# One-core language tower: the first batch's order of tiles and loads, and the place of GpSimd's side work in each batch

## The chip, the cores and the metric

One core of a Trainium2 chip runs the whole program. The metric is the device time of one launch in microseconds (us); lower is better. Five engines work side by side, each on its own list of instructions: PE (TensorE, matrix products), DVE (VectorE), ACT (ScalarE), POOL (GpSimd) and SP (SyncE, which here only issues transfers). They wait for each other through semaphores. A transfer (DMA) is issued by SP or ACT and carried out by 16 DMA engines.

## The reference

For 8 sequences of 256 tokens with width 192 the program computes an embedding, an attention block with 12 heads of 64 and a feed-forward block:

```
h = tok_embedding(x) * sqrt(192) + positions
a = layernorm(h);  q, k, v = a @ qkv_w.T              # 12 heads of 64
s = (q @ k.T + q . (tab_kv[iv] + tab_kh[ih])) / 8     # relative keys, rows and columns of a 15-wide grid
p = softmax(s)
o = p @ v + p . (tab_vv[iv] + tab_vh[ih])             # relative values
h = h + o @ proj_w.T + proj_b
h = h + gelu(layernorm(h) @ in_w.T + in_b) @ out_w
```

The relative part of the scores is the product of each query with 17 + 15 window tables (a grid of 17 rows and 15 columns of tokens). All is float32; precision is kept by splitting a value in a rounded high part (`..._hi`, written by ACT) and the rest (`..._lo`, written by DVE or POOL).

## The kernel before, in words

The order on every engine is written out by hand. A batch is one sequence. Its work falls in *tiles*, each of which PE fills in one of four PSUM banks that are dealt out in turn, and ACT and DVE then empty: `x` (the normalised input, turned), `q` (3 tiles, queries), `k` (3, keys), `a` (4, relative keys by grid row), `b` (3, relative keys by grid column), `v` (4, values), and behind the heads `r0, c0, r1, c1` (relative values) and `o` (projection). A tile can only be filled when the tile four places earlier in the deal has been moved out of its bank.

A batch runs 12 steps, one for each head. At even steps PE makes the scores of two heads (L1043), DVE their maxima (L863), ACT the exponentials (L699), DVE the reciprocals of the sums (`invert_sums`, L868), POOL scales the probabilities (`scale`, L537, one for each head, in the order of heads), PE turns them (`turn_p`, L1053, two steps behind), ACT and DVE split them (L708, L186 `PT_lo`), and PE multiplies with the values (`values`, L1066 to L1068, three steps behind). `plan` deals the tiles of the next batch and of the one before to these steps. At step 3 DVE normalises the input of the batch after next (`normalise`, `hn`, L838); this happens in batches 0 to 5.

The relative keys take a way of their own. ACT empties `a` tiles into `a_stage` and `b` tiles into `b_stage`; `place_rows` (8 transfers, L406) and `place_columns` (4 transfers, L414) bring them into `rel_whole`, over all four groups of 32 partitions; POOL then splits them in three thirds (`place_rel`, L504 and L186, two instructions of 128x512 each), and copies the queries out of their near layout in three thirds (`copy_q`, L515, two casts each). Scores of heads 0 to 3 need the first third of both, and so on. `rel_ready` counts the thirds.

In front of batch 0 the tiles of batch 0 are made in ten steps of `FIRST_FRONT` without any heads to hide behind, while the inputs still arrive: the weights come in six chunks (`raw`, each split by ACT in `split` and by POOL), and the window tables of the keys (`key_raw`, split to `key_hi`, `key_lo`) in four transfers, onto a tile that POOL has zeroed first. POOL's `COPY_Q, PLACE_REL = (3, 7, 10), (8, 9, 11)` names the heads behind whose scaling its thirds for the next batch stand.

## Time and profile before

| | |
|---|---|
| time, median of 3 runs | 520.98 us (520.51 to 522.43) |
| time of the profiled execution | 523.22 us |
| its span, first to last instruction | 521.4 us |
| PE busy | 479.7 us, 92% of the span |
| DVE busy | 379.6 us, 73% |
| ACT busy | 342.2 us, 66% |
| POOL busy | 239.0 us, 46% |
| mean granted TensorE clock | 0.98 of full speed |

Busy time is the time in which an engine has an instruction under way; its share is over the whole span, so it hides that some stretches have other limits. The profiled execution lasted 1.8 us longer than its span (523.22 against 521.4), which lies before the first and behind the last instruction. Times in the trace are from the start of the span.

### The profile page before, as it was taken

Reading aid. Unit: us, or ns where it says so; the run is one execution under the profiler, and the core shown is the slowest. Engines: PE = TensorE matmul, PEld = TensorE weight load, DVE = VectorE, ACT = ScalarE, POOL = GpSimd, SP = SyncE. Lnnn points to the kernel's source line nnn. Section 1 sums busy time; section 2 is a strip of 40 time slices with the busy share of each in tenths; the row PEclk is TensorE's granted clock in tenths of the full one; section 3 lists DMA queues with packets and bytes.
Section 4 is the critical chain, followed back from the end, with each engine's and each line's share of the span. In section 5 each row is a group of like instructions: output and inputs, shape, how many; then the busy total and the mean of one; then the engine's idle time right before and its main releaser. Section 6 shows DMA issues by size and latency. Waiting matters only on the chain.

```text
span 521.4 us, 11973 instructions
## 1 busy us (share of the span) xinstructions
PE 479.7 (92%) x4448; PEld 449.4 (86%) x4448; DVE 379.6 (73%) x956; ACT 342.2 (66%) x926; POOL 239.0 (46%) x225
## 2 busy tenths in 40 slices
PE   4976898999999999999999999999998898799996
PEld 4966787988998999889988998899997787799996
DVE  5576657888888888888888887978798798632220
ACT  3546686787677858785877678777876767343431
POOL 3867645734744383448335742665366452000000
PEclk9999898999999999999999999999999899799999
DMA  8743021004000400120022002200223000000000
GB/s 216 126 74 107 1 39 25 3 1 62 1 3 1 62 1 3 16 47 2 2 32 31 2 3 33 30 1 2 35 30 106 1 3 1 0 16 16 31 31 31
DMA packets 14163, 15.99 MB, mean 31 GB/s; under 512 B 7581, under 2 KB 11876, under 8 KB 13892
## 3 DMA queue, kind: packets, MB, share of 16 engines
q1 hardware_dynamic: 13842, 14.80, 14.3%
q8 instruction: 36, 0.59, 0.5%
q10 hardware_dynamic: 264, 0.43, 0.5%
q14 instruction: 21, 0.17, 0.1%
HBM read 7.36 MB, written 2.36 MB: 19 GB/s over the span
## 4 chain that ended last, share of the span: by engine, by line
PE 48%; DVE 26%; ACT 13%; issue 7%; POOL 2%; DMA 2%; ACTq 1%; SPq 0%; DVEq 0%; POOLq 0%
PE bank L1024 13%; ACT P L699 6%; PE bank L1209 6%; PE bank L1150 6%; PE bank L1053 5%; DVE negmax L863 5%; DVE OT L665 4%; PE bank L1043 4%; PE bank L1079 4%; DVE PT_lo L186 4%; PE bank L1073 3%; DVE hn L838 3%; PE bank L1066 2%; DVE k_lo L186 2%; DVE WT L186 2%
## 5 line engine op out<-in xcount | busy, mean ns | idle before, releaser
L537 POOL TENSOR_TENSOR P<-P,rden 128x512 f32<-128x512 f32 x96 | 99.2, 1043 | 176.6 <-DVE rden L868 176.6
L699 ACT ACTIVATE P<-bank,negmax 128x256 f32<-128x256 f32 x192 | 89.3, 471 | 17.9 <-DVE negmax L863 16.5
L708 ACT ACTIVATE PT_hi<-bank 128x512 fp32r<-128x512 f32 x96 | 57.4, 598 | 56.9 <-PE bank L1053 56.7
L665 DVE TENSOR_TENSOR OT<-bank,OT 64x225 f32<-64x225 f32 (+2 forms) x224 | 84.7, 378 | 5.4 <-PE bank L1073 0.5
L1053 PE MATMUL bank<-ident,P 128*128 128x128 f32 x384 | 62.6, 286 | 16.8 <-DVE PT_lo L186 14.0
L186 DVE TENSOR_TENSOR PT_lo<-bank,PT_hi 128x512 fp32r<-128x512 f32 x96 | 65.2, 679 | 11.0 <-ACT PT_hi L708 10.7
L1053 PEld LDWEIGHTS bank<-ident,P 128*128 128x128 f32 x384 | 41.8, 143 | 29.0 <-issue 16.8
L863 DVE TENSOR_REDUCE negmax<-bank 128x2 f32<-128x512 f32 x96 | 61.5, 682 | 6.0 <-PE bank L1043 5.9
L1066 PE MATMUL bank<-PT_hi,V_hi 128*128 128x256 f32 x192 | 61.7, 321 | 3.0 <-ACT OT L717 1.1
L1024 PE MATMUL bank<-x_hi,wa_hi 128*128 128x256 f32 x192 | 56.0, 301 | 3.3 <-DVE x_lo L186 3.3
L1073 PE MATMUL bank<-WT,val_sb 96*64 96x90 f32 (+1 forms) x528 | 54.9, 257 | 0.4
L1068 PE MATMUL bank<-PT_lo,V_hi 128*128 128x256 f32 x192 | 54.1, 282 | 0.0
L1067 PE MATMUL bank<-PT_hi,V_lo 128*64 128x256 f32 x192 | 53.8, 280 | 0.0
L186 DVE TENSOR_TENSOR WT<-bank,WT 32x256 fp32r<-32x256 f32 x96 | 40.5, 422 | 17.5 <-ACT WT L715 15.9
L1024 PE MATMUL bank<-x_hi,wa_lo 128*128 128x256 f32 x192 | 52.5, 284 | 0.0
L1073 PEld LDWEIGHTS bank<-WT,val_sb 96*64 96x64 f32 x528 | 49.4, 147 | 1.1 <-DVE OT L665 0.9
L1066 PEld LDWEIGHTS bank<-PT_hi,V_hi 128*128 128x128 f32 x192 | 36.5, 190 | 11.1 <-ACT OT L717 7.9
L1079 PE MATMUL bank<-near_hi,key_hi 128*34 128x90 f32 (+3 forms) x272 | 44.0, 215 | 1.0 <-DVE k_lo L624 1.0
L1079 PE MATMUL bank<-near_hi,key_lo 128*34 128x90 f32 (+3 forms) x272 | 44.0, 215 | 0.0
L1079 PE MATMUL bank<-near_lo,key_hi 128*34 128x90 f32 (+3 forms) x272 | 44.0, 216 | 0.0
L1024 PEld LDWEIGHTS bank<-x_hi,wa_hi 128*128 128x128 f32 x192 | 37.3, 194 | 4.4 <-issue 3.2
L1024 PE MATMUL bank<-x_lo,wa_hi 128*128 128x256 f32 x144 | 41.0, 285 | 0.0
(112 smaller groups left out, 1304.5 us busy)
## 6 DMA issues: line engine op xcount, KB each, us to landing
rel_whole<-rel_stage SPq DMA_DIRECT2D x32, 96.0 KB, 3.4
rel_whole<-rel_stage SPq DMA_DIRECT2D x28, 90.0 KB, 2.9
out<-OT SPq DMA_DIRECT2D x8, 192.0 KB, 2.0
raw_sb<-in_qkw SPq DMA_DIRECT2D x3, 384.0 KB, 8.3
raw_sb<-in_qkw SPq DMA_DIRECT2D x6, 192.0 KB, 8.1
val_raw<-in_val_rel SPq DMA_DIRECT2D x3, 264.0 KB, 5.7
pw_sb<-in_proj_w SPq DMA_DIRECT2D x1, 576.0 KB, 5.3
rel_whole<-in_w SPq DMA_DIRECT2D x1, 576.0 KB, 4.2
```

The source lines that it names most:

```text
L186: return eng.tensor_tensor(low, whole, high.bitcast(F32), ALU.subtract)
L537: pool.tensor_tensor(P[h % 3][:], P[h % 3][:], rden[:, h % 4, :].unsqueeze(2).to_broadcast([128, TC, S]), ALU.mult).then_inc(probs_scaled, 1)
L665: ins = eng.tensor_tensor(dst, src, dst, ALU.add)
L699: ins = act.activation(P[h % 3][:, t, :], score_bank[h % 2][:, t * S:t * S + S], ACT.Exp, bias=negmax[:, h % 4, t:t + 1], accum_out=den[:, ...
L708: act.activation(PT_hi[h % 2][:], pt_bank[:, :].rearrange("p (k q) -> p k q", k=TC), ACT.Copy).then_inc(pt_hi_ready, 1)
L863: dve.tensor_reduce(negmax[:, h % 4, :], score_bank[h % 2][:, :].rearrange("p (t s) -> p t s", t=TC), AX.X, ALU.max, negate=True).then_inc ...
L1024: ins = mm(out_t, *((x, wt) if x_stays else (wt, x)), start=(n == 0), stop=(n == len(terms) - 1))
L1053: ins = pe_.transpose(pt_bank[:, k * S + t * 128:k * S + t * 128 + 128], P[h % 3][:, t, k * 128:k * 128 + 128], ident[:])
L1066: mm(U, V_hi[p][:, k, h, :], PT_hi[h % 2][:, k, :], start=(k == 0), stop=False)
L1068: ins = mm(U, V_hi[p][:, k, h, :], PT_lo[h % 2][:, k, :], start=False, stop=(k == TC - 1))
L1073: return mm(out_t, val_sb[:, g * DH:g * DH + DH], sums, start=True, stop=True)
L1079: ins = mm(out_t, key[:, cols], queries(q), start=(n == 0), stop=(n == len(terms) - 1))
```

## The change

It has two parts. In front of batch 0, the `a` and `b` tiles are made ahead of the `k` tiles; the key tables arrive as one transfer of a whole 128x1092 array behind the first two weight chunks (prepared with its zeros on the host, so that POOL's clearing falls away); ACT rounds them ahead of the `x` tile and splits the later weight chunks behind `x` and `q`; POOL's splits, copies and castings take another order; and `place_columns` for batch 0 is issued by SP behind `place_rows`, with `load_late` (projection and feed-forward weights) moved behind the first `rel_ready` wait. In every batch, POOL's side work stands behind other heads.

```diff
-FIRST_FRONT = [[("x", 0)], [("q", 0), ("q", 1)], [("q", 2), ("k", 0)], [("k", 1), ("k", 2)], [("a", 0), ("a", 1)],
-               [("a", 2), ("a", 3)], [("b", 0), ("b", 1)], [("b", 2)], [("v", 0), ("v", 1)], [("v", 2), ("v", 3)]]
+FIRST_FRONT = [[("x", 0)], [("q", 0), ("q", 1)], [("q", 2)], [("a", 0), ("a", 1)], [("a", 2), ("a", 3)],
+               [("b", 0), ("b", 1)], [("b", 2), ("k", 0)], [("k", 1), ("k", 2)], [("v", 0), ("v", 1)], [("v", 2), ("v", 3)]]
...
-COPY_Q, PLACE_REL = (3, 7, 10), (8, 9, 11)
+COPY_Q, PLACE_REL = (1, 5, 9), (7, 11, 11)
...
-        embeddings_behind, added_behind = {0: (5,), 1: (6, 7)}, {0: (2, 3), 2: (4, 5), 3: (6, 7)}
+        embeddings_behind, added_behind = {0: (5,), 2: (6, 7)}, {0: (2, 3), 2: (4,), 3: (5, 6, 7)}
...
+            load_chunks(0, 2)
+            sp.dma_start(key_raw, key_ab).then_inc(ld_rel, 16)
+            load_chunks(2, len(chunks))
...
             place_rows(sp, Batch(0))
-            load_late()
+            place_columns(sp, Batch(0))
             for k in range(1, B):
                 wait(sp, rel_ready, THIRDS * k)
+                if k == 1:
+                    load_late()
                 place_rows(sp, Batch(k))
                 place_columns(sp, Batch(k))
...
-            pool.memset(key_raw[:], 0.0).then_inc(zeroed, 1)
...
+            low_weights(0, 2)
+            pool.wait_ge(key_split, 1)
+            high_low(pool, key_lo[:], key_raw[:], key_hi[:]).then_inc(key_split, 1)
+            low_weights(2, 4)
+            pool.wait_ge(raw_lo, 4)
+            copy_q(Batch(0), 0)
+            low_weights(4, len(chunks))
+            place_hot()
...
             split(0)
             std(0)
             split(1)
-            split(2)
+            act.wait_ge(ld_rel, 16)
+            act.activation(key_hi[:], key_raw[:], ACT.Copy).then_inc(key_split, 1)
...
-                if step == 0:
-                    for n in range(3, len(chunks)):
+                if step in (0, 2):
+                    for n in (2, 3) if step == 0 else (4, 5):
                         split(n)
-                if step == 1:
-                    act.wait_ge(ld_rel, 16 * 4)
-                    act.activation(key_hi[:], key_raw[:], ACT.Copy).then_inc(key_split, 1)
...
                 if step == 7:
-                    place_columns(act, Batch(0))
                     std(1)
```

On SP's queue, behind the loads, the transfers of batch 0 stood like this before (`rel_whole<-rel_stage` at L406 is `place_rows`; `pw_sb`, `b_sb`, `w1a_raw`, `w1b_raw` are `load_late`):

```order
L439 DMA val_raw<-in_val_rel 32x2112 x3
L406 DMA rel_whole<-rel_stage 16x1536 x4
L406 DMA rel_whole<-rel_stage 1x16x96 x4
L442 DMA pw_sb<-in_proj_w 128x6x192
L443 DMA b_sb<-in_b 128x6
L446 DMA w1a_raw<-in_w 16x6144
L446 DMA w1b_raw<-in_w 16x3072 x2
```

and now (L413 is `place_columns`):

```order
L438 DMA val_raw<-in_val_rel 32x2112 x3
L405 DMA rel_whole<-rel_stage 16x1536 x4
L405 DMA rel_whole<-rel_stage 1x16x96 x4
L413 DMA rel_whole<-rel_stage 15x1536 x4
L441 DMA pw_sb<-in_proj_w 128x6x192
L442 DMA b_sb<-in_b 128x6
L445 DMA w1a_raw<-in_w 16x6144
L445 DMA w1b_raw<-in_w 16x3072 x2
```

The four column transfers came from ACT's queue to SP's, between the rows and the late weights.

On ACT, in front of batch 0, from the second weight chunk to the copies of `v` (`rel_stage` is what the `a` and `b` tiles are emptied into), the order before was:

```order
L680 ACTIVATE wb_hi<-raw_sb 128x768
L588 ACTIVATE near_hi<-bank 128x256x2 x2
L746 ACTIVATE key_hi<-key_raw 128x1092
L588 ACTIVATE near_hi<-bank 128x256x2
L588 ACTIVATE k_hi<-bank 128x2x255
L749 ACTIVATE key_hot_sb<-key_hot_raw 128x256
L588 ACTIVATE k_hi<-bank 128x2x255 x2
L588 ACTIVATE rel_stage<-bank 34x6x3x25 x3
```

and now:

```order
L692 ACTIVATE wb_hi<-raw_sb 128x768
L705 ACTIVATE key_hi<-key_raw 128x1092
L587 ACTIVATE x_hi<-bank 128x256
L588 ACTIVATE x_hi<-bank 64x256
L692 ACTIVATE wa_hi<-raw_sb 128x768
L692 ACTIVATE wb_hi<-raw_sb 128x768
L600 ACTIVATE near_hi<-bank 128x256x2 x3
L692 ACTIVATE wa_hi<-raw_sb 128x768
L692 ACTIVATE wb_hi<-raw_sb 128x768
L600 ACTIVATE rel_stage<-bank 34x6x3x25 x3
```

`key_hi` moved ahead of `x_hi`, the last two weight splits behind the queries, and the relative tiles ahead of the keys.

On POOL, in a middle batch, from the scaling of heads 0 and 1 (`P<-P,rden`; `h_sb` is the bias; `q_hi`, `q_lo` are `copy_q`, `rel` is `place_rel`), the order before was:

```order
L537 TENSOR_TENSOR P<-P,rden 128x512 x2
L521 TENSOR_TENSOR h_sb<-h_sb,pb_sb 128x384
L537 TENSOR_TENSOR P<-P,rden 128x512 x2
L515 COPY q_hi<-near_hi 128x512
L515 COPY q_lo<-near_lo 128x512
L537 TENSOR_TENSOR P<-P,rden 128x512 x4
L515 COPY q_hi<-near_hi 128x512
L515 COPY q_lo<-near_lo 128x512
L537 TENSOR_TENSOR P<-P,rden 128x512
L504 TENSOR_TENSOR rel<-rel_whole,in_low 128x512
L186 TENSOR_TENSOR rel<-rel_whole,rel 128x512
L537 TENSOR_TENSOR P<-P,rden 128x512
```

and now:

```order
L547 TENSOR_TENSOR P<-P,rden 128x512 x2
L521 TENSOR_TENSOR h_sb<-h_sb,pb_sb 128x384
L515 COPY q_hi<-near_hi 128x512
L515 COPY q_lo<-near_lo 128x512
L547 TENSOR_TENSOR P<-P,rden 128x512 x4
L515 COPY q_hi<-near_hi 128x512
L515 COPY q_lo<-near_lo 128x512
L547 TENSOR_TENSOR P<-P,rden 128x512 x2
L504 TENSOR_TENSOR rel<-rel_whole,in_low 128x512
L186 TENSOR_TENSOR rel<-rel_whole,rel 128x512
L547 TENSOR_TENSOR P<-P,rden 128x512 x2
```

The first query copy moved from behind head 3 to behind head 1, the first `place_rel` from behind head 8 to behind head 7; the other two thirds now both stand behind head 11.

## Rows read from the trace of the kernel before

**Rows 1.** The page: busy time of PE, and bytes moved in 40 slices.
```profile
PE 479.7 (92%) x4448; PEld 449.4 (86%) x4448; DVE 379.6 (73%) x956; ACT 342.2 (66%) x926; POOL 239.0 (46%) x225
...
GB/s 216 126 74 107 1 39 25 3 1 62 1 3 1 62 1 3 16 47 2 2 32 31 2 3 33 30 1 2 35 30 106 1 3 1 0 16 16 31 31 31
```

**Rows 2.** The chain that ended last, in order of time: start, duration (us), what.
```profile
36.89 5.41 DMA rel_whole<-rel_stage
42.46 1.05 POOL rel L504
...
44.88 3.13 POOL rel L504
...
53.85 1.11 PE bank L1053 x4
```

**Rows 3.** SP's queue in order of time: start, duration, what it issued.
```profile
30.93 5.46 SPq L406 DMA_DIRECT2D rel_whole<-rel_stage  x8
...
38.81 1.22 SPq L446 DMA_DIRECT2D w1b_raw<-in_w  x2
...
176.11 3.35 SPq L414 DMA_DIRECT2D rel_whole<-rel_stage  x4
```

**Rows 4.** ACT in order of time, in front of batch 0.
```profile
12.16 0.84 ACT L680 ACTIVATE wa_hi<-raw_sb 128x768 fp32r<-128x768 f32 x1 [1.03 <-DMA raw_sb<-in_qkw]
14.36 0.38 ACT L575 ACTIVATE x_hi<-bank 128x256 fp32r<-128x256 f32 x1 [1.36 <-PE bank L1011]
...
20.87 1.10 ACT L746 ACTIVATE key_hi<-key_raw 128x1092 fp32r<-128x1092 f32 x1
...
33.73 3.98 ACTq L414 DMA_DIRECT2D rel_whole<-rel_stage  x4
```

**Rows 5.** PE in order of time: embeddings, q2, first and stalled relative keys.
```profile
20.15 1.46 PE L999 MATMUL bank<-etab_sb,onehot 70*128 70x192 f32 x8
21.32 0.42 PE L1024 MATMUL bank<-x_hi,wa_hi 128*128 128x256 f32 x1
...
26.25 0.21 PE L1079 MATMUL bank<-near_hi,key_hi 128*34 128x90 f32 x1
...
28.83 0.23 PE L1079 MATMUL bank<-near_hi,key_hi 128*34 128x90 f32 x1 [1.04 <-DVE k_lo L624]
```

**Rows 6.** DVE in order of time, in front of batch 0.
```profile
23.68 0.73 DVE L618 SCALAR_TENSOR_TENSOR near_lo<-bank,near_hi 128x512 fp32r<-128x512 f32 x1 [1.80 <-ACT near_hi L588]
...
38.38 0.67 DVE L838 TENSOR_SCALAR hn<-h_sb,mv,rstd 128x192 f32<-128x192 f32 x2
...
44.59 2.50 DVE L186 TENSOR_TENSOR val_sb<-val_raw,val_sb 32x2112 fp32r<-32x2112 f32 x1 [1.07 <-ACT val_sb L756]
```

**Rows 7.** POOL: its last query copy in front of batch 0.
```profile
33.16 1.11 POOL L515 CAST q_lo<-near_lo 128x512 fp32r<-128x512 f32 x1
```

**Rows 8.** The transfers into rel_whole of batch 2: times to landing.
```profile
DMA to landing us min/median/max: 2.4/2.9/3.7
```

**Rows 9.** DVE in batch 2: the normalisation.
```profile
159.89 2.44 DVE L838 TENSOR_SCALAR hn<-h_sb,mv,rstd 128x192 f32<-128x192 f32 x2
```

**Rows 10.** POOL in batch 2: a query copy, and the scaling of head 8.
```profile
159.94 1.13 POOL L515 CAST q_hi<-near_hi 128x512 fp32r<-128x512 f32 x1
...
182.33 1.04 POOL L537 TENSOR_TENSOR P<-P,rden 128x512 f32<-128x512 f32 x1 [3.58 <-DVE rden L868]
```

**Rows 11.** PE turning probabilities: head 3 in batches 0 and 2, head 8.
```profile
64.91 0.63 PE L1053 MATMUL bank<-ident,P 128*128 128x128 f32 x4 [0.65 <-DVE PT_lo L186]
...
164.27 0.63 PE L1053 MATMUL bank<-ident,P 128*128 128x128 f32 x4 [0.84 <-DVE PT_lo L186]
...
184.83 0.66 PE L1053 MATMUL bank<-ident,P 128*128 128x128 f32 x4
```

**Rows 12.** PE's waits, 290 to 340 us: us in total, times, longest.
```profile
PE bank L1053 <- DVE PT_lo L186: 1.0, 2, 0.7
```

**Rows 13.** PE's waits, 340 to 390 us (batch 6), same columns.
```profile
PE bank L1053 <- DVE PT_lo L186: 0.2, 1, 0.2
```

More of the change, by code:

```diff
@@ L522, in add_bias @@
                                    ALU.add).then_inc(bias_added, 1)
-            for j in range(TILES["q"]):
+            low_weights(0, 2)
[6 more added lines that the diff above has]
+            place_hot()
+            pool.wait_ge(raw_lo, len(chunks))
+            pool.wait_ge(key_split, 2)
+            for j in range(1, TILES["q"]):
                 copy_q(Batch(0), j)
@@ L547, in batch @@
                     if h in PLACE_REL and b.exists(1):
-                        place_rel(b.after(1), PLACE_REL.index(h))
+                        for j in range(THIRDS):
+                            if PLACE_REL[j] == h:
+                                place_rel(b.after(1), j)
             def split_w1(n):
@@ L912, in _ @@
             for step, tl in enumerate(first_front):
-                if step == 2:
+                if step == 4:
                     dve.wait_ge(ld_t0, 16 * 3)
@@ L919, in _ @@
                     embed(c)
+                if step == 3:
+                    aggregate(1)
                 if step == 4:
-                    aggregate(1)
-                if step == 5:
                     dve.tensor_tensor(val_t0s[:], val_t0_sb[:, 0, :], val_t0_sb[:, 1, :], ALU.add).then_inc(t0_ready, 1)
@@ L1280 @@
     hot[token, ROWS + (token - 1) % SIDE] = 1.0
+    key_ab = np.zeros((2 * DH, A_COLS + B_COLS), np.float32)
+    by_row = np.concatenate([key_rel[:ROWS, :ROWS], key_rel[NGRP:NGRP + 1, :ROWS]]).transpose(2, 0, 1)
+    by_column = np.concatenate([key_rel[ROWS:NGRP, :SIDE], key_rel[NGRP + 1:, :SIDE]]).transpose(2, 0, 1)
+    for e in range(2):
+        own = key_ab[DH * e:DH * e + DH]
+        own[:, :A_COLS].reshape(DH, ROWS + 1, 2, ROWS)[:, :, e] = by_row
+        own[:, A_COLS:].reshape(DH, SIDE + 1, 2, SIDE)[:, :, e] = by_column
     arrays = {
@@ L1288 @@
         "proj_b": a["proj_b"],
[L1289 to L1290 removed]
+        "key_ab": key_ab,
         "key_t0": np.stack([a["tab_kv"][0], a["tab_kh"][0]], axis=1),
```

52 lines of the change are left out of this document (22 added, 30 removed).

## Prediction

> **What bounds the kernel now.** I read the page first: PE is busy for 479.7 of 521.4 us [rows 1], so a change can only gain where PE stands still. Then the chain of work that ended last. From batch 0 on it runs mostly through PE; ahead of it, it doesn't. There it runs through a transfer of relative keys that took 5.41 us, and then through POOL's splitting of them from 42.46 to PE's first turn of probabilities at 53.85 [rows 2]. So the front is bounded by when the last of the 12 transfers into `rel_whole` lands (42.4), plus POOL's three thirds, a bias and one scaling (11.4 us). The queue views show why it lands late: ACT issues the four column transfers from 33.73 for 3.98 us [rows 4], while SP has gone on from the rows (30.93, 5.46 us) to the late weights, the last issued at 38.81 [rows 3]. By the shapes in the code 1.3 MB of weights share the DMA engines with 0.36 MB that somebody waits for; in a middle batch, undisturbed, these transfers land 2.9 us after their issue [rows 8].
>
> Last I took PE's waits batch by batch. In a middle batch PE stands still in two places, about 1.0 us together [rows 12]; the larger is the turn of head 3's probabilities, 0.84 us behind DVE's `PT_lo` [rows 11]. Followed back, DVE is late there because of `hn`: two instructions took 2.44 us [rows 9] where the same two took 0.67 us in the front, while POOL did nothing [rows 6]. POOL's query copy, two casts of 1.13 and 1.20 us, starts 0.05 us after `hn` [rows 10], and lasts as long. In batch 6, which has no `hn`, the wait is gone (0.2 us left) [rows 13], though POOL's copy is there.
>
> **The front, step by step.** The eight embedding matmuls at 20.15 now stand behind the third query tile, so that tile starts at 20.15 instead of 21.32 [rows 5]. From its start to the end of `near_lo` was 23.68 + 0.73 - 21.32 = 3.09 us [rows 5, 6], so the relative keys can start at 23.24 instead of 26.25. From there to SP's first row transfer it was 30.93 - 26.25 = 4.68 us, of which PE stood 1.04 for a `k_lo` [rows 3, 5] that is no longer ahead; 3.64 stay, and the start is 26.9. ACT has two weight splits in that stretch (0.84 us each [rows 4]); they fill the time while PE makes the first `a` tile, and cost at most 0.5 us if not. The SP queue then issues 12 transfers: 5.46 + 3.35 us [rows 3], the last of them starting 0.8 us before the end at 35.7 - 0.8 = 34.9; landing 2.9 us later is 37.8, against 42.46. Gain 4.7 us.
>
> Does the key table come in time? One chunk of 384 KB made way for 546 KB. In the first slice 216 GB/s were moved [rows 1], so the other 162 KB cost 0.75 us: the chunk was awaited until 12.16 [rows 4], the table is there at about 12.9, and is rounded by 14.0 (`key_hi` took 1.10 us [rows 4]), just ahead of `x_hi`, which PE lets start at 14.36 [rows 4]. Cost 0, but only 0.3 us of cover; one microsecond more of delay would go straight into the front. POOL's `key_lo` then has from 14.0 to 23.2. POOL's list in the front holds the same splits, casts and copies as before, which ended at 33.16 + 1.11 = 34.3 [rows 7]; the transfers land at 37.8, so it stays hidden with 3.5 us in hand. It's the cover of the whole reordering on POOL. PE makes the keys behind the relative tiles while the transfers run; scores can't start before the first third (37.8 + 2.4 = 40.2) anyway. The late weights are issued behind the thirds, more than a batch ahead of the projection that needs them: 0.
>
> POOL's thirds hold 2.1 us too much, because an instruction that takes 1.05 us once lasted 3.13 us [rows 2] against DVE's `val_sb`, 2.50 us from 44.59 [rows 6]. That DVE instruction moves up with the rest (it hangs on the `x` tile of batch 1), so I let the collision stay. If it slipped clear, 2.1 us more would be gained; that is one end of the range. The Trainium skill (SBUF — State Buffer, section Who interferes with whom) says that a VectorE instruction with two SBUF inputs and a reading GpSimd instruction exclude each other for the whole instruction, by the order of issue; both collisions above look like it.
>
> **The columns on SP.** On ACT they could have gone at about 29.5, when the last `b` tile is emptied, beside SP's rows; on SP they wait for 26.9 + 5.46 = 32.4. The rows' transfers are then through, so the price of one queue is up to 1.3 us (landing 36.5 or 37.8); it's in the sum. In return ACT gets 3.98 us back, which starts `v` and the `x` of batch 1 earlier by as much as POOL's path gains; without that, PE's first scores, which need `x` too by the order of PE's list, would keep the gain. The Trainium skill (DMA: Bandwidth & Descriptors, Issuing engines are not separate DMA queues) holds that a second issuing engine saves only the sequencer's time; by this rule the move costs these 1.3 us and frees nothing on the DMA engines.
>
> **The batches.** The first query copy moves from behind head 3 to behind head 1, one pair of heads ahead of `hn`; POOL then has only the scaling of head 3, which ends as `hn` begins. `hn` should take 0.7 us, DVE's next maxima wait for PE's scores instead, and the 0.84 us wait goes in batches 1 to 5, 0.65 us in batch 0 [rows 11]: 5 x 0.84 + 0.65 = 4.9 us. Below, nothing, if something else is late next; above, 1.77 us a batch, all that `hn` loses. Batch 6 says that 0.84 is right.
>
> Against that, the first `place_rel` now stands ahead of head 8's scaling. It waits for the column transfers, the last issued at 176.11 + 3.35 - 0.8 = 178.7 [rows 3]; with 2.9 us it lands at 181.6. Two POOL instructions (2.35 us from start to start of the next) and a scaling of 1.04 give 185.0 for head 8, where it was 183.4 [rows 10], and PE wants it at 184.83 [rows 11]. Head 9's scaling follows at once and comes no later than before, when the same two POOL instructions stood between 8 and 9. That is a wait of about 0.3 us on PE with hand-over, in batches 1 to 6: +1.8 us. Its ends: 0, if it lands 0.3 us sooner; 1.0 us, at the longest landing of 3.7 us [rows 8]. In batch 0 there is more room. The other two thirds, behind head 11, replace a copy and a third that stood between heads 10 and 11 and behind 11; next batch's first scores need only the first third: 0.
>
> **Sum.** -4.7 - 4.9 + 1.8 = -7.8 us. The profiled execution's 523.22 would become 515.4; it lies 2.2 us above the median of the runs shown, so the median goes from 520.98 to 513.2.
>
> **Rivals.**
> 1. *The front gains little.* The key table lands late, or SP's queue is slower with 12 transfers, or PE's scores are late by another chain (`v`, `x`, DVE). For it: 0.3 us of cover, a path of seven short steps. Against: every resource has slack on paper. Two to three of 4.7 us: 515.5 to 517.
> 2. *More than forecast.* `val_sb` slips clear of POOL (-2.1), and the 0.2 us wait that even batch 6 has [rows 13] goes in six batches (-1.2): 509.9 to 511.
> 3. *The side work gives nothing*, because the wait behind head 7 takes what `hn` gives back: at a landing of 3.7 us, 6 x 1.0 = 6.0 against 4.9. The front stays: 521 - 4.7 + 1.1 = 517.4.
> 4. *Slower than before.* The same wait behind head 7, but larger: POOL is in order, so heads 8 and 9 both wait for the columns. It turns the whole change when it costs PE more than (4.7 + 4.9 + 2.6) / 6 = 2.0 us a batch, that is a landing of 4.7 us. No landing in batch 2 was longer than 3.7 [rows 8], but 5.41 occurred beside other traffic [rows 2]. Time: 524.
>
> **How the numbers follow.** A difference of 0.5% (2.6 us) is about what a measurement of this kernel can tell from none. Chances: forecast 0.60 (511 to 515.5), rival 1 0.13, rival 2 0.15, rival 3 0.08, rival 4 0.04. The range runs from 509.5 (rival 2's far end) to 517.5 (rivals 1 and 3). Faster by over 0.5% is under 518.4: 0.92; within 0.04 (the tail of rivals 1 and 3); slower 0.04.
>
> **What would show it.** In the changed profile: SP's first row transfer near 26.9 with twelve in one run; the first `rel` instruction near 37.8; the first turn near 49.1; `hn` at about 0.7 us for two and no wait at head 3's turn; a new wait `rel` <- transfer on POOL behind head 7 and about 0.3 us of PE waiting for POOL's `P` at head 8. A middle batch is about 0.5 us shorter. I am wrong if `key_hi` starts after 13.3, if `hn` still takes over 2 us against another POOL instruction, or if PE's wait at head 8 exceeds 0.8 us.

## The result, and the profile after

| | before | changed |
|---|---|---|
| time, median of 4 runs | 520.75 us (520.19 to 522.43) | 514.82 us (513.81 to 516.53) |
| ratio, 95% interval | | 0.9873 (0.9845 to 0.9902) |
| time and span of the profiled execution | 523.22 and 521.4 us | 515.01 and 513.2 us |

By the ratio the change takes 1.3% off, about 6.6 us; the two medians above lie 5.9 us apart. A second series of the same kernel gave 0.985 (0.9828 to 0.9871). Forecast were 513.2 us for the median and 515.4 us for the profiled execution. The profiled execution of the kernel before lies 2.5 us above its median, that of the changed kernel 0.2 us above, so the two profiles differ by more (8.2 us) than the medians do.

Two lines of the page of the changed kernel: busy time, and the chain that ended last by engine.

```profile
PE 477.5 (93%) x4448; PEld 448.2 (87%) x4448; DVE 371.2 (72%) x956; ACT 341.5 (67%) x926; POOL 238.5 (46%) x224
...
PE 62%; ACT 10%; DVE 7%; POOL 6%; DMA 5%; issue 4%; SPq 4%; POOLq 0%; DVEq 0%
```

PE's busy time is down by 2.2 us, the span by 8.2 [rows 1]: six of them were idle time of PE. The other two are busy time that got shorter, and that turns out to matter below.

Where the time went shows best at the starts of the first scores of each batch (PE, `k_hi,q_hi`), in us:

| from | to | before | changed | difference |
|---|---|---|---|---|
| start of span | PE's first turn | 53.85 | 50.44 | -3.41 |
| first turn | batch 1's first scores | 38.46 | 37.03 | -1.43 |
| batch 1 | batch 6 (five batches) | 252.56 | 248.69 | -3.87 |
| batch 6 | batch 7 | 48.87 | 49.34 | +0.47 |
| batch 7 | end of span | 127.66 | 127.70 | +0.04 |

Now the rows behind it. PE of the changed kernel in order of time (start, duration, what; in brackets how long it stood before and for whom): the first embedding, the first product of `q`, the first relative key, the first turn, and in batch 2 the turns of heads 3 and 8.

```profile
8.29 1.00 PE L1008 MATMUL bank<-etab_sb,onehot 70*128 70x192 f32 x2 [8.29 <-DMA pe_sb<-in_pe]
...
17.73 0.58 PE L1033 MATMUL bank<-x_hi,wa_hi 128*128 128x256 f32 x1 [0.54 <-DVE x_lo L186]
...
24.95 0.21 PE L1088 MATMUL bank<-near_hi,key_hi 128*34 128x90 f32 x1 [0.30 <-DVE near_lo L630]
...
50.44 0.66 PE L1062 MATMUL bank<-ident,P 128*128 128x128 f32 x4 [1.08 <-POOL P L547]
...
157.69 0.60 PE L1062 MATMUL bank<-ident,P 128*128 128x128 f32 x4
...
178.56 0.66 PE L1062 MATMUL bank<-ident,P 128*128 128x128 f32 x4 [0.40 <-POOL P L547]
```

The relative keys start at 24.95 instead of 26.25 [rows 5], though the first matmul starts late: 8.29, where it was 6.71 in the profile before. Head 3's turn has no wait any more; head 8's has one of 0.40 [rows 11].

SP's queue of the changed kernel has rows and columns in one run [rows 3]:

```profile
28.23 5.01 SPq L405 DMA_DIRECT2D rel_whole<-rel_stage  x8
33.30 3.43 SPq L413 DMA_DIRECT2D rel_whole<-rel_stage  x4
```

and ACT has the key table ahead of `x_hi` [rows 4]:

```profile
13.82 1.11 ACT L705 ACTIVATE key_hi<-key_raw 128x1092 fp32r<-128x1092 f32 x1 [1.22 <-DMA key_raw<-in_key_ab]
15.94 0.38 ACT L587 ACTIVATE x_hi<-bank 128x256 fp32r<-128x256 f32 x1 [1.01 <-PE bank L1020]
```

POOL of the changed kernel in the front (first third, the instruction that meets `val_sb`) and in batch 2 (`place_rel` behind head 7, then heads 8 and 9) [rows 2, 10]:

```profile
39.19 1.04 POOL L504 TENSOR_TENSOR rel<-rel_whole,in_low 128x512 fp32r<-128x512 f32 x1 [2.65 <-DMA rel_whole<-rel_stage]
...
42.66 3.28 POOL L186 TENSOR_TENSOR rel<-rel_whole,rel 128x512 fp32r<-128x512 f32 x1
...
175.09 1.04 POOL L504 TENSOR_TENSOR rel<-rel_whole,in_low 128x512 fp32r<-128x512 f32 x1 [5.27 <-DMA rel_whole<-rel_stage]
...
177.46 2.04 POOL L547 TENSOR_TENSOR P<-P,rden 128x512 f32<-128x512 f32 x2
```

DVE of the changed kernel: `val_sb` in the front, `hn` in batch 2 [rows 6, 9]:

```profile
41.94 2.85 DVE L186 TENSOR_TENSOR val_sb<-val_raw,val_sb 32x2112 fp32r<-32x2112 f32 x1 [1.07 <-ACT val_sb L765]
...
154.31 0.66 DVE L847 TENSOR_SCALAR hn<-h_sb,mv,rstd 128x192 f32<-128x192 f32 x2
```

`hn` is 0.66 us for two instead of 2.44. The instruction that collides with `val_sb` is now `L186` at 3.28 us, where `L504` had 3.13: the collision stayed.

### The profile page after: what moved, and what is told of

It is laid out like the page before. It is cut to its first block, busy times and chain, and to the rows that moved or that the text cites. A ratio compares the mean times of both kernels' runs of the same rounds, so it can differ in the third digit from the quotient of the medians.

```text
span 513.2 us, 11968 instructions
## 1 busy us (share of the span) xinstructions
PE 477.5 (93%) x4448; PEld 448.2 (87%) x4448; DVE 371.2 (72%) x956; ACT 341.5 (67%) x926; POOL 238.5 (46%) x224
## 4 chain that ended last, share of the span: by engine, by line
PE 62%; ACT 10%; DVE 7%; POOL 6%; DMA 5%; issue 4%; SPq 4%; POOLq 0%; DVEq 0%
PE bank L1033 17%; PE bank L1062 7%; PE bank L1052 6%; PE bank L1218 6%; PE bank L1159 6%; PE bank L1088 5%; DMA rel_whole<-rel_stage 4%; PE bank L1082 4%; ACT P L712 4%; PE bank L1075 3%; SPq L413 3%; POOL rel L186 3%; DVE OT L677 3%; PE bank L1077 3%; PE bank L1076 2%
## 5 line engine op out<-in xcount | busy, mean ns | idle before, releaser
L186 DVE TENSOR_TENSOR PT_lo<-bank,PT_hi 128x512 fp32r<-128x512 f32 x96 | 65.4, 681 | 9.4 <-ACT PT_hi L721 9.1
L1062 PEld LDWEIGHTS bank<-ident,P 128*128 128x128 f32 x384 | 41.6, 141 | 24.4 <-issue 10.9
L186 DVE TENSOR_TENSOR WT<-bank,WT 32x256 fp32r<-32x256 f32 x96 | 40.5, 422 | 19.3 <-ACT WT L728 17.7
L504 POOL TENSOR_TENSOR rel<-rel_whole,in_low 128x512 fp32r<-128x512 f32 x24 | 25.0, 1041 | 39.2 <-DMA rel_whole<-rel_stage 39.2
## 6 DMA issues: line engine op xcount, KB each, us to landing
raw_sb<-in_qkw SPq DMA_DIRECT2D x3, 384.0 KB, 10.9
```

The lines of the kernel that those rows point to most:

```text
L186: return eng.tensor_tensor(low, whole, high.bitcast(F32), ALU.subtract)
L1062: ins = pe_.transpose(pt_bank[:, k * S + t * 128:k * S + t * 128 + 128], P[h % 3][:, t, k * 128:k * 128 + 128], ident[:])
```

## The experiments

Twelve runs were made (two of them repeat the changed kernel and the one before), in three series, each compared with the kernel before in the same series. "Saved" is the ratio's distance from one, times 521 us; its interval is 0.7 to 1.6 us either way.

| kernel | median us | ratio to before (95%) | saved |
|---|---|---|---|
| changed, again | 514.37 | 0.9850 (0.9828 to 0.9871) | 7.8 |
| front alone | 517.94 | 0.9921 (0.9897 to 0.9944) | 4.1 |
| side work alone | 518.18 | 0.9924 (0.9904 to 0.9945) | 4.0 |
| changed, first third behind head 8 | 511.61 | 0.9799 (0.9776 to 0.9821) | 10.5 |
| before, query copy behind head 1 | 516.63 | 0.9894 (0.9876 to 0.9911) | 5.5 |
| before, late weights later | 521.23 | 0.9992 (0.9978 to 1.0005) | 0.4 |
| changed, `val_sb` later | 512.26 | 0.9814 (0.9798 to 0.9830) | 9.7 |
| both of the last two improvements | 509.21 | 0.9758 (0.9736 to 0.9780) | 12.6 |
| changed, late weights close | 514.82 | 0.9864 (0.9834 to 0.9894) | 7.1 |
| changed, columns on ACT | 516.01 | 0.9880 (0.9849 to 0.9912) | 6.3 |
| changed, key table a chunk later | 515.28 | 0.9866 (0.9836 to 0.9895) | 7.0 |
| before, again | 521.92 | 0.9993 (0.9971 to 1.0015) | 0.4 |

### The two parts apart

The front alone is the changed kernel with `COPY_Q, PLACE_REL` as before:

```diff
-COPY_Q, PLACE_REL = (1, 5, 9), (7, 11, 11)
+COPY_Q, PLACE_REL = (3, 7, 10), (8, 9, 11)
```

> The changed kernel with POOL's side work back behind its old heads (COPY_Q (3, 7, 10), PLACE_REL (8, 9, 11)); the front as changed. Theory (the two parts add up): only the front's gain is left. In the trace of the changed kernel the first turn of probabilities came 3.4 us earlier than before, so about 520.8 - 3.4 = 517.4 us, the normalisation in each batch is back at 2.4 us for two instructions, and PE waits 0.8 us at head 3's turn. Rival (the front's gain is lost again in batch 0, whose gaps swallow it): within 1 us of the kernel before.

The side work alone is the kernel before with the numbers of the changed one, and with the loop that lets two thirds stand behind one head:

> The kernel before with only POOL's side work moved (COPY_Q (1, 5, 9), PLACE_REL (7, 11, 11)). Theory: the traces give 1.2 us for each of batches 1 to 5 by the shorter normalisation, about 1.4 in batch 0, and cost 0.3 to 0.4 us at head 8 in batches 1 to 6: 520.8 - 6.0 - 1.4 + 2.0 = 515.4 us. Rival (the front made room for it, and alone it gives only the 0.84 us stalls less the head 8 waits): 517.7 us.

Measured: 4.1 and 4.0 us saved, together 8.1 where both at once save 6.6 to 7.8. The parts add up within what can be measured. The front came out as expected before it ran (517.4 against 517.94). The side work didn't: by its theory 5.4 us would be saved, by its rival 3.1, and 4.0 (2.9 to 5.0) were. Its profile shows what the theory had wrong: batches 1 to 5 gave 4.07 us and the last step from batch 6 to 7 took 0.40 back, as expected, but from the first turn to batch 1 it took 37.99 us instead of 38.46, a gain of 0.5 and not of 1.4. Against the prediction's -4.9 + 1.8 = -3.1 both terms were larger, as the next two kernels show. The front itself was not taken apart further than the runs below do; what each step of its new order gives is read from the trace and not tested alone.

The changed kernel itself was run and profiled once more.

> The changed kernel once more. Its first matmul started at 8.3 us, before at 6.7, both waiting for the load of the position table. Theory 1 (the key table's load slows the loads ahead of it): again near 8.3 us, and the time again near 514.8. Theory 2 (the arrival of the first loads varies from one execution to the next by this much): anywhere between 6.5 and 8.5 us, and where it is earlier the span is shorter by as much.

514.37 us, 7.8 saved. PE's first matmul was at 7.10 us in its profile, so theory 1 falls; but the span was no shorter for it, as theory 2 had it. The profile was taken in its longest execution (516.45 us), and what was different in that one is told below, under the front and under batch 0.

### The query copy alone

```diff
-COPY_Q, PLACE_REL = (3, 7, 10), (8, 9, 11)
+COPY_Q, PLACE_REL = (1, 7, 10), (8, 9, 11)
```

> The kernel before with one thing changed: POOL's first third of the query copy stands behind the scaling of head 1 instead of head 3, the other two thirds and all of place_rel stay. Theory 1: hn in step 3 falls from 2.44 to about 0.66 us in batches 1 to 5 and from 1.96 in batch 0, and the whole of what DVE is late by reaches the scores of the next step: 1.15 to 1.18 us in each of five batches and about 1.4 in batch 0, as the distance between scores suggests, together 6 to 7 us. Theory 2: only the stall of 0.84 us at head 3's turn is won, five times, and 0.65 in batch 0: 4.9 us. Theory 3 (rival): the copy behind head 1 delays the scaling of head 2 or 3 there, and half of it is lost: 2 to 3 us. If theory 1 holds, this kernel alone is as fast as the changed one with its front.

One moved pair of casts saves 5.5 us (4.6 to 6.5). That is far from the rival, but the time can't choose between 4.9 (theory 2) and 6 to 7 (theory 1). The profile can: for the batches 1 to 5 theory 1 is right (1.15 us each, below), for batch 0 it is wrong (0.44 us, not 1.4). And the kernel isn't as fast as the changed one (5.5 saved against 6.6 to 7.8). DVE and PE of that kernel in batch 2, in order of time:

```profile
158.25 0.66 DVE L838 TENSOR_SCALAR hn<-h_sb,mv,rstd 128x192 f32<-128x192 f32 x2
```

```profile
161.28 0.34 PE L1023 MATMUL bank<-val_t,at 128*128 128x384 f32 x1
161.45 0.34 PE L1024 MATMUL bank<-wb_lo,x_hi 128*128 128x384 f32 x1
161.63 0.60 PE L1053 MATMUL bank<-ident,P 128*128 128x128 f32 x4
```

and the matmul in front of the stall in the kernel before:

```profile
163.09 0.34 PE L1024 MATMUL bank<-wb_lo,x_hi 128*128 128x384 f32 x1
```

What is one stall of "0.84 us" [rows 11] worth? The whole of batch 2, from its first scores to those of batch 3, by window: length, then busy time and instructions of PE, weight loads, DVE, ACT and POOL, then the granted clock. First the kernel before, then this one:

```profile
142.85:193.31 50.46, 49.15 (x496) 45.79 (x496) 43.05 (x104) 37.40 (x106) 26.64 (x26) 1.00 0.11 17
```

```profile
141.19:190.53 49.34, 48.89 (x497) 45.87 (x496) 41.41 (x104) 37.29 (x106) 26.78 (x26) 1.00 0.12 18
```

The batch is 1.12 us shorter: 0.86 us of idle time, and 0.26 us in which PE counted as busy. Most of the second part is overlap. Back-to-back matmuls start 0.17 us apart here though each lasts 0.34, so the last one before a stall still counts as busy for 0.17 us in which no other starts. From its start to that of the turn it is 164.27 - 163.09 = 1.18 us in the kernel before [rows 11] and 161.63 - 161.45 = 0.18 in this one: the stall shown as 0.84 costs 1.00 us. The other 0.12 us of the batch lie elsewhere in it and were not followed. The idle time in brackets understates a stall. From batch 1 to batch 6 this kernel needs 246.81 us where the one before needs 252.56: 1.15 us for each of five stalls.

### The first third behind head 8

```diff
-COPY_Q, PLACE_REL = (1, 5, 9), (7, 11, 11)
+COPY_Q, PLACE_REL = (1, 5, 9), (8, 11, 11)
```

> The changed kernel with the first third of the relative keys behind head 8 again, the other two behind head 11. Theory: PE's wait for the scaling of head 8 (0.2 to 0.4 us in batches 1 to 6) goes, the rest stays: 1.9 us faster than the changed kernel, about 513. Rival: PE's wait at head 8 only moves to the next wait of the batch (DVE's low part), so no difference (under 0.5 us).

It saves 2.8 us more than the changed kernel in the same series (511.61 against 514.37; 1.9 were expected, and under 0.5 by the rival). The waits of PE between 120 and 345 us (us in total, times, longest), first of the changed kernel and then of this one, say why:

```profile
PE bank L1062 <- POOL P L547: 1.6, 5, 0.4
```

```profile
PE bank L1062 <- DVE PT_lo L186: 1.1, 5, 0.2
```

The wait for POOL's `P` isn't in the second list at all; what is left there stands in the first too. And the batch as a window, the changed kernel and this one:

```profile
137.27:187.03 49.76, 48.95 (x495) 45.86 (x495) 41.42 (x104) 37.33 (x106) 26.62 (x25) 1.00 0.11 18
```

```profile
135.99:185.35 49.36, 48.93 (x495) 45.91 (x494) 41.41 (x104) 37.27 (x106) 26.68 (x26) 1.00 0.12 18
```

From batch 1 to batch 7 it is 295.79 against 298.03 us, 0.37 us for each of six waits. So the second half of the side work, the first third behind head 7, costs 2.2 us and brings nothing; the first half alone had saved 5.5, both 4.0. What else the side work moves is worth nothing measurable: from batch 1 to batch 7 the kernel with the query copy alone takes 295.71 us, and this one, with all of the side work but that third, 295.79.

### Where the late weights stand

In the kernel before, `load_late` was moved behind the first wait for `rel_ready`:

```diff
             place_rows(sp, Batch(0))
-            load_late()
             for k in range(1, B):
                 wait(sp, rel_ready, THIRDS * k)
+                if k == 1:
+                    load_late()
```

> The kernel before with only the late weights moved: SP issues the projection and feed-forward weights behind its first wait for rel_ready instead of behind place_rows of batch 0. Theory 1: the last column transfer of batch 0, which took 5.4 us from issue to landing beside them, takes about 3.1, POOL's first third comes that much sooner and the first turn stands 2.0 to 2.3 us earlier: 518.5 to 518.8 us where the kernel before has 520.8. Theory 2 (rival): the landing stays near 5 us, because the row transfers and the queue of the last one set it and not the late weights, and the time does not change. Theory 3: the transfer lands sooner but DVE's val_sb and POOL's split then meet as before, and about half, 1 us, is left.

And in the changed kernel it was moved back, right behind the columns:

```diff
             place_columns(sp, Batch(0))
+            load_late()
             for k in range(1, B):
                 wait(sp, rel_ready, THIRDS * k)
-                if k == 1:
-                    load_late()
```

> The changed kernel with one thing undone: SP issues the late weights right behind the last column transfer again instead of behind its first wait for rel_ready. Theory 1: beside them the last column transfer takes 5 to 5.5 us from issue to landing instead of 3.1, the first turn stands 2.0 to 2.3 us later, and the time is 516.5 to 517.0 us instead of 514.5. Theory 2 (rival): issued behind it, the late weights stand behind its packets in the DMA engines' rings and leave it alone, as in the timed runs of the kernel before with only the late weights moved, where nothing was won: 514.3 to 515.0 us.

The first kernel's transfer does land sooner. ACT's last column issue there ends at 34.50 + 3.98 = 38.48, and POOL starts 2.40 us later; in the kernel before it was 33.73 + 3.98 = 37.71 and 42.46 [rows 2, 4], 4.75 us. POOL and PE of the kernel with the late weights moved:

```profile
40.88 1.04 POOL L505 TENSOR_TENSOR rel<-rel_whole,in_low 128x512 fp32r<-128x512 f32 x1 [6.63 <-DMA rel_whole<-rel_stage]
```

```profile
22.11 0.42 PE L1025 MATMUL bank<-x_hi,wa_hi 128*128 128x256 f32 x1
22.37 0.28 PE L1025 MATMUL bank<-x_lo,wa_hi 128*128 128x256 f32 x1
```

Its first turn is at 52.33, 1.5 us earlier, and yet twelve timed runs show 0.4 us saved (-0.3 to 1.1). Part of the answer is in the chain of this kernel. It no longer runs through the transfer, but through ACT's rounding of `val_sb`, DVE's split of it, and then `near_lo` and the maxima of the first scores:

```profile
42.94 1.98 ACT val_sb L757
...
44.94 1.31 DVE val_sb L186
...
47.88 0.69 DVE near_lo L619
```

So there is a second chain close behind the first, and 2.3 us off the first can't all be had. The other part is PE's start (last section): it reached its first relative key 0.8 us later than in the profile before. Each timed run has its mean granted clock on record, and that hints at one thing more. It was 0.980 in five runs of the kernel before and in three of this one; the medians of these are 522.17 and 521.25 us, 0.9 us apart. But it was 0.987, where the kernel before has its shortest times, in 8 of its 17 runs and in only 1 of the 12 of this one. So the sooner landing may give about 0.9 us, which a less lucky fall of the low clock takes back; with so few runs this is not shown, and it stays open.

The second kernel is plain: nothing. Its rows on SP, and POOL's first third:

```profile
32.64 3.43 SPq L413 DMA_DIRECT2D rel_whole<-rel_stage  x4
36.11 0.56 SPq L441 DMA_DIRECT2D pw_sb<-in_proj_w  x1
```

```profile
38.56 1.04 POOL L503 TENSOR_TENSOR rel<-rel_whole,in_low 128x512 fp32r<-128x512 f32 x1 [2.69 <-DMA rel_whole<-rel_stage]
```

From the end of the last column issue (36.07) to POOL it is 2.49 us; in the changed kernel 39.19 - 36.73 = 2.46. So theory 2 holds. In the kernel before SP issued the weights from 36.43 to 40.03 us, across ACT's issue of the last columns (36.89 to 37.71), and the last columns landed 5.41 us after their issue began; without the weights it is 3.06, and with the weights right behind them on the same queue 3.11. What the changed kernel needed was the columns in front of the weights on SP's queue, not the move behind the wait. Whether the order or the common queue is what protects them isn't shown: no run has the weights ahead of the columns on one queue.

### The columns on ACT's queue

```diff
-            place_columns(sp, Batch(0))
...
                 side(tl[:1] if step == 6 else tl)
+                if step == 6:
+                    place_columns(act, Batch(0))
+                    side(tl[1:])
```

> The changed kernel with the four column transfers of batch 0 on ACT's queue again, between the copies of tile b2 and of the first k tile. Theory 1: the last one is issued about 1.4 us sooner and the first third of rel is ready that much sooner, but ACT is held for about 4 us, so the k copies, V and val_sb's rounding come 4 us later than now; PE's v tiles and the first scores then wait for ACT, and the first turn is 0.5 to 2.5 us later: 515 to 517 us. Theory 2 (rival): those copies have slack in front of the first scores, and the earlier landing is won: 513.0 to 513.5 us.

The time is as theory 1 had it (515 to 517 us), and its first half is in the profile. ACT issues the columns beside SP's rows, and is held for 4.15 us with three copies of `k` queued behind:

```profile
29.76 4.15 ACTq L413 DMA_DIRECT2D rel_whole<-rel_stage  x4
33.95 1.57 ACT L599 ACTIVATE k_hi<-bank 128x510 fp32r<-128x510 f32 x3 [4.22 <-issue]
```

POOL starts the first third 36.37 - 7.15 = 29.22 us after PE's first matmul, 1.7 us sooner than the changed kernel (30.90), and this is won for nothing:

```profile
36.37 1.04 POOL L503 TENSOR_TENSOR rel<-rel_whole,in_low 128x512 fp32r<-128x512 f32 x1 [1.35 <-DMA rel_whole<-rel_stage]
```

```profile
35.65 0.44 PE L1035 MATMUL bank<-wa_hi,x_hi 128*128 128x384 f32 x1 [1.23 <-DVE k_lo L635]
...
40.42 0.44 PE L1020 MATMUL bank<-ident,hn 128*128 128x128 f32 x2 [1.71 <-DVE V_lo L186]
```

PE waits for ACT's and DVE's copies, and the first turn comes at 51.27, or 2.0 us later than in the changed kernel from PE's first matmul on. POOL's path had no part in it: in this kernel its splitting didn't meet `val_sb` (no instruction over 1.29 us), and it was through at 43.5, 3.7 us sooner than in the changed kernel by the same count. The ratio is 0.0016 (0.8 us) above that of the kernel with the late weights close, in the same series; the intervals overlap, and the profile is the better witness. The Trainium skill (DMA: Bandwidth & Descriptors, Issuing engines are not separate DMA queues) holds that a second issuing engine saves only the sequencer's time and that this is usually small. The trace agrees with the first half: what changed is when the columns were issued. Here the sequencer's time was not small: 1.7 us on one side, 4.15 us of ACT on the other.

But the held ACT is only the smaller part of the loss. `hn` of the front, 0.67 us in every other profile [rows 6], took 2.42 us in this one, because POOL's splitting of `rel` now lay beside it. DVE of this kernel, and the same copy of `v` in the changed kernel:

```profile
37.48 2.42 DVE L849 TENSOR_SCALAR hn<-h_sb,mv,rstd 128x192 f32<-128x192 f32 x2
39.82 1.94 DVE L186 TENSOR_TENSOR V_lo<-bank,V_hi 128x384 fp32r<-128x384 f32 x4
```

```profile
37.85 1.97 DVE L186 TENSOR_TENSOR V_lo<-bank,V_hi 128x384 fp32r<-128x384 f32 x4
```

From PE's first matmul on, `V_lo` starts at 39.82 - 7.15 = 32.67 us here and at 37.85 - 8.29 = 29.56 there, 3.1 us later. 1.75 us of that is `hn` and 1.36 us is ACT (by so much the last `k_lo` ends later, 37.30 - 7.15 against 37.08 - 8.29). PE's wait of 1.71 us for `V_lo` above is about as long as what `hn` lost. So this kernel does not show what the columns on ACT cost by themselves. With `hn` clear of POOL the first turn would come 2.0 - 1.75 = 0.25 us later than in the changed kernel, by an estimate from these rows; that kernel was not run.

### The key table a chunk later

```diff
-            load_chunks(0, 2)
+            load_chunks(0, 3)
             sp.dma_start(key_raw, key_ab).then_inc(ld_rel, 16)
-            load_chunks(2, len(chunks))
+            load_chunks(3, len(chunks))
```

> The changed kernel with the key table behind three weight chunks instead of two. Theory 1: the table lands about 0.9 us later, ACT rounds it that much later in front of x's copies, x, q and everything behind stand 0.5 to 0.9 us later: 515.0 to 515.5 us. Theory 2 (rival): the third chunk then comes sooner and its splits are what POOL and PE wait for, or ACT's rounding still ends ahead of the x product as now, and the time is the same within 0.3 us: 514.3 to 514.8 us.

```profile
15.43 1.11 ACT L705 ACTIVATE key_hi<-key_raw 128x1092 fp32r<-128x1092 f32 x1 [2.43 <-DMA key_raw<-in_key_ab]
16.45 0.36 ACT L587 ACTIVATE x_hi<-bank 128x256 fp32r<-128x256 f32 x1
```

ACT's rounding now runs straight into `x_hi`, which in the changed kernel still waited 1.01 us for PE; from PE's first matmul to the first `q` product it is 9.88 instead of 9.44 us. This is 0.4 us in the trace; the time (515.28, inside theory 1's 515.0 to 515.5) points the same way, but 0.5 us more than the 514.82 of the kernel with the late weights close, in the same series, is too little to confirm it.

### `val_sb` out of POOL's way

The split of the value tables went from the front to step 7 of batch 0 (with its buffers moved so that nothing else waits):

```diff
-                if step == 10:
-                    dve.wait_ge(val_split, 1)
-                    high_low(dve, val_sb[REL:2 * REL], val_raw[REL:2 * REL], val_sb[REL:2 * REL]).then_inc(val_split, 1)
...
+                    if b.i is None and b.k == 0 and s == 7:
+                        dve.wait_ge(val_split, 1)
+                        high_low(dve, val_sb[REL:2 * REL], val_raw[REL:2 * REL], val_sb[REL:2 * REL]).then_inc(val_split, 1)
```

> The changed kernel with one instruction pair moved: DVE splits the value tables (val_sb, two operations of 32x1056 each) at step 7 of batch 0 instead of in front of the first scores, and nothing else. Theory 1: POOL's first two thirds of the relative keys (L504, L186, 3.3 us where they meet val_sb) fall to about 1.1 us each for the one that met it, scores and the first turn come 2.1 us sooner, and batch 0 loses less than 0.5 us at step 7: 1.6 to 2.1 us less than the changed kernel, 512.3 to 512.8 us. Theory 2 (rival): DVE's maxima and reciprocals meet POOL there instead, or the PV products wait for V's low half at step 7, and under 0.5 us is left.

It saves 9.7 us where the changed kernel saves 6.6 to 7.8. POOL's second and third instruction pairs are as short as the first (compare 3.28 above), and `val_sb` takes 2.35 us at step 7 of batch 0, where it does less harm:

```profile
41.89 1.28 POOL L186 TENSOR_TENSOR rel<-rel_whole,rel 128x512 fp32r<-128x512 f32 x1
```

```profile
66.34 2.35 DVE L186 TENSOR_TENSOR val_sb<-val_raw,val_sb 32x2112 fp32r<-32x2112 f32 x1
```

The first turn comes 40.16 us after PE's first matmul instead of 42.15: 2.0 us, of which batch 0 gives back 0.5. The move itself is 1.5 us of it, from POOL's first third to the first turn (9.72 instead of 11.25 us); 0.4 us lie ahead of the relative keys, where this profile had a luckier start (last section).

With the first third behind head 8 as well, this is the fastest kernel of the study:

> The same move of val_sb on top of the version that places the first third of the relative keys behind head 8 again (511.6 us). Theory 1: the two gains lie in different stretches and add up: 509.5 to 510.0 us. Theory 2 (rival): the gain of val_sb is nothing by itself, and this kernel stays within 0.5 us of 511.6.

509.21 us, 2.4% below the kernel before: the two gains add up, as theory 1 had it (509.5 to 510.0).

### The kernel before, once more

> The kernel before, unchanged, profiled once more. The first profile of it was taken in an execution of 523.2 us, while most timed runs lie near 521.3. Theory 1: the executions differ in where PE's gaps in batch 0 and in batch 7 meet a lower granted clock, each stretch of half clock costing up to about 1 us, and the front and the batches between are the same within 0.2 us: the first turn again near 53.7 less what the first loads differ by, the batches 1 to 5 50.5 us each. Theory 2 (rival): the landing of the last column transfer varies, and is 3 instead of 5.4 us in the typical execution, which would explain why moving the late weights alone won nothing.

The second profile repeats the first: first turn at 53.72, five batches of 50.5 us each, and the same landing (5.29 us; 5.2 to 5.4 in all four profiles that have the weights beside it); so theory 2 falls. This profile too was taken in an execution of 523.3 us, above the median of its kernel, so the profiles of before may hold a microsecond that most executions don't. The last column transfer in its chain:

```profile
36.87 5.29 DMA rel_whole<-rel_stage
```

## Why the prediction was right, and where it wasn't

**The front: forecast -4.7, measured -3.4 to the first turn.** In the five profiles with this front the first turn stands at 49.5 to 51.1 us (mean 50.2), in four with the old one at 53.6 to 53.9 (mean 53.7), so -3.4 is near the typical -3.6. Counted from PE's first matmul on, it is -5.0 in this profile and -3.2 in the changed kernel's second one. There the relative keys came 0.8 us later after the first `q` product (last section), and POOL's first third 0.9 us later after SP's first row transfer, as the last columns took 3.98 us to land. The steps: from the first `q` product to the first relative key 10.10 before and 7.22 now, where 7.09 was forecast; from there to SP's first row transfer 4.68 and 3.28 (forecast 3.64); from there to POOL's first third 11.53 and 10.96 (forecast 10.9). Missed was a step before all of these: the start itself. In five profiles of the old order of loads, PE's first matmul stands between 6.24 and 6.80 us; in the nine of the new order between 7.10 and 8.33. On average that's 1.1 us lost, 1.6 in the profile of the changed kernel. DVE's first one-hot, which waits for the very first transfer, is late by as much. That transfer is issued at 0.74 us in every profile, and the key table's only at 3.9, so the table doesn't stand ahead of it, and moving the table a chunk back didn't bring the start forward (8.33). The cause stays open.

**The key table.** The forecast had it rounded just ahead of `x_hi` with 0.3 us of cover. It is so, and the cover was 1.01 us. But `key_hi` started at 13.82 us, and a start after 13.3 was named as a sign of being wrong. It cost nothing only because PE's first matmul, and `x_hi` with it, was 1.6 us late too: the sign was given in absolute time, and what counts is the distance between the two. The later table, which was rounded 1.6 us later after PE's first matmul (7.10 against 5.53), ate it up.

**Late weights and the columns.** The landing was forecast at 2.9 us from the start of the last issue, and the chain of the changed kernel has it at 3.08:

```profile
35.94 3.08 DMA rel_whole<-rel_stage
```

That rested on the weights being out of the way, and with them right behind on the same queue it holds as well (3.11). That the columns on SP cost up to 1.3 us was short as a landing (1.7 us), and wrong as a loss for this kernel: on ACT they made it no faster, in part because `hn` then met POOL. The second chain, through ACT's `k`, `V`, `x` and `val_sb`, was in the forecast in one sentence, as the reason why SP had to take them.

**`hn`: forecast -4.2 in batches 1 to 5, measured -5.75.** The mechanism was right and shown alone, by one moved pair of casts. Mis-sized was the term of 0.84 us a batch: it was read from the idle time, and the batch got 1.15 us shorter. In batch 0 it is the other way round: 0.65 forecast, 38.46 - 38.02 = 0.44 measured with the copy alone.

For the collision behind it the prediction named the Trainium skill (SBUF — State Buffer, Who interferes with whom), with the wrong one of two cases. Instructions with two SBUF inputs meet POOL's reads by that section, which fits `val_sb`. `hn` reads one tile; for that the same section of the Trainium skill names a second case, that a `tensor_scalar` can enter a mode that uses both port pairs. The traces agree with both: `hn` 0.66 alone, 2.44 beside casts, 2.42 beside `rel`; POOL's split 1.04 to 1.28 alone, 3.13 and 3.28 beside `val_sb`.

**The first third behind head 7: forecast +1.8, measured +2.2** (0.37 in six batches, forecast 0.3). The wait shown is 0.3 to 0.4 us, so the landing was forecast well, and the sign of being wrong (over 0.8 us) stayed away.

**Batch 0 gave 1.4 us instead of 0.65.** With the copy alone `hn` gave 0.44. The rest is mostly the clock, by the traces, and was in no step of the forecast. The granted clock in the stretch around the first turn, first of the kernel before, then of the changed kernel, then of its second profile:

```profile
54.00:58.00 4.00, 4.00 (x20) 3.87 (x21) 0.78 (x2) 3.00 (x11) 1.76 (x2) 0.61 0.00 0
```

```profile
50.00:54.00 4.00, 3.11 (x22) 2.82 (x23) 1.90 (x4) 2.87 (x11) 4.00 (x5) 1.00 0.96 335
54.00:58.00 4.00, 4.00 (x61) 3.79 (x59) 3.57 (x11) 2.81 (x6) 2.58 (x3) 1.00 0.02 7
```

```profile
50.00:54.00 4.00, 2.94 (x11) 2.81 (x12) 1.43 (x3) 1.79 (x7) 4.00 (x6) 0.50 1.02 320
54.00:58.00 4.00, 4.00 (x33) 3.99 (x32) 1.71 (x5) 2.69 (x9) 3.13 (x4) 0.68 0.07 27
```

In the kernel before PE worked without a pause from 54 to 58 at 0.61 of full speed, after the gap of 2.2 us in front of its first turn; it's the lower level, 1.2 GHz, for most of the stretch. In the first profile of the changed kernel the low stretch came at 42 to 46 (0.56 and 0.58), while POOL's thirds and not PE set the time, and the gap in front of the first turn was 1.08 us. In the second that gap was 2.2 us, the low stretch came behind it, and from the first turn to batch 1 took 37.85 us instead of 37.03. So of the 1.43 us, about 0.8 depend on where a low stretch falls, not on the change. The front alone says the same: from the first turn to batch 1 it took 36.83 us, though its `hn` still took 2.42 us there, and it had the full clock in every window from 46 to 92 us, where the changed kernel had 0.80 and 0.77 between 74 and 82. How the 1.43 us divide exactly isn't shown. The five batches in the middle have the full clock in every profile.

**The sum.** -7.75 forecast on the profiled execution (with batch 0), -8.2 measured, from terms that were off by +1.3 (front), -0.8 (batch 0), -1.5 (`hn`) and +0.4 (head 7); the last two are measured in other kernels than the changed one, so the sum is good to 0.1 or 0.2. The total was closer than its terms because they were off in both directions. That is luck, and so is the part that the clock gave in batch 0. The median (514.82 against 513.2) was missed by 1.6 us: the two medians lie 5.9 us apart where the profiles lie 8.2 apart, because the profiled execution of the kernel before was one of its longer ones. The profile's front is nearly as short of the forecast as rival 1 had it, by another cause. Rival 3, that the side work gives nothing, falls with 4.0 us saved by it alone; rival 4 falls with 0.37 us a batch, far from 2.0. Rival 2 was half a description of a better kernel: `val_sb` clear of POOL does give about 2 us in the times (1.5 in the trace), but only when it is moved.

## What to carry to other kernels

An instruction that lasts three times as long as its twin elsewhere in the same trace is the first thing to look for. Here that was `hn` (2.44 against 0.67) and POOL's split (3.13 against 1.05), each cured by moving one pair of instructions, for 5.5 and about 2 us. Price a stall by the distance between starts of work, not by the idle time shown. Test each moved item by itself: of the two that mattered in the side work one gave 5.5 us and the other took 2.2 back. Before you shorten the longest chain, find the one behind it; a transfer that landed 2.3 us sooner after its issue brought at most 1.1 us in the times. And after every move look again for such twins: the columns on ACT pushed POOL's splitting onto an `hn` that had stood free before.

## What the runs showed of the hardware

**The level of the first matmuls can't be read from the granted clock.** In every profile the first `q` products of 256 columns start 0.21 us apart, later 0.12 us apart, and the granted clock reads 1.00 in both stretches. 256 columns in 0.213 us are 1.2 per ns. The step to the faster spacing came at 19.7 in the profile of the kernel before, at 22.4 with the late weights moved (rows above, where the duration falls from 0.42 to 0.28), and at 21.9 and 22.4 in the two profiles of the changed kernel. The Trainium skill (TensorE: Matmul & The Clock Gate, Part 1: The HAM clock gate) says that the number of slow matmuls at the start differs between runs of one kernel. The traces agree: 17 products stand 0.21 us apart in the changed kernel's first profile and 26 in its second. Each costs 0.09 us against the faster spacing, and it shows: over the nine profiles of the new order the stretch from the first `q` product to the first relative key grows from 6.81 us (12 slow products) over 7.22 (17) to 8.03 (26). In the old order it takes 10.0 to 10.2 us in four profiles and 11.35 in the fifth, the one with the late weights moved, where the slow spacing lasted longest.

**The last batch spreads by 1.8 us.** From the first scores of batch 7 to the end it took 126.1 to 127.9 us over 14 profiles, with the same instructions. PE has gaps there, and stretches of lower clock fall differently among them. The kernel with the first third behind head 8 took 126.6 us and had the full clock in every window from 385 to 430 us; the kernel before took 127.7 and had one at 0.77. One window of each:

```profile
406.00:412.00 6.00, 5.13 (x52) 4.61 (x53) 5.61 (x13) 4.36 (x14) 3.46 (x4) 1.00 0.02 4
```

```profile
406.00:412.00 6.00, 5.29 (x43) 4.74 (x42) 4.28 (x10) 3.89 (x14) 1.93 (x3) 0.77 0.01 3
```

The clock isn't all of it, since the shortest one (126.1, side work alone) had a window at 0.72. The spread is as large as the effect of a single step, so such a step is better read from its own stretch of the trace than from the total.
